# Scores and transposed probabilities of a windowed attention in one ring of four PSUM banks, with new order tables

### Which function is being tuned?

```python
def local_attention(q, k, v):
    b, h, n, d = q.shape
    w = n // WINDOW                                  # 4 windows of 128
    bq = q.reshape(b, h, w, WINDOW, d) * QK_SCALE
    ...
    bk, bv = (look_around(bk), look_around(bv))      # the window before and this one: 256 keys
    sim = jnp.einsum('bhwid,bhwjd->bhwij', bq, bk)
    mask = (i < j) | (i > j + WINDOW) | (j == -1)
    sim = jnp.where(mask, -jnp.finfo(sim.dtype).max, sim)
    attn = jax.nn.softmax(sim, axis=-1)
    out = jnp.einsum('bhwij,bhwjd->bhwid', attn, bv)
    return out.reshape(b, h, n, d)

def _layer(x, wqkv, qs, ksc, wo, lg, lb, w1, b1, w2, b2):
    qkv = shift_token(x) @ wqkv
    ...                                              # l2norm of q and k, rotary
    x = x + local_attention(q, k, v) @ wo
    h = layernorm(shift_token(x)) * lg + lb
    a, g = jnp.split(h @ w1 + b1, 2, axis=-1)
    return x + (a * gelu(g)) @ w2 + b2
```

### What does the change do?

The two banks sc and the two banks pt become one ring of four. Group g (two heads) has its scores, and later its transposed probabilities, in bank g % 4. A score step no longer waits for masks; it waits for the copies of the transposed probabilities that were in its two banks, those of the window before. A turn_p step waits only for its exponential. In ORDERS the two score steps of a window come next to each other on TensorE, before the turn_p steps (once with a fin between them, a step in which TensorE has no work). The positions of the feed-forward steps and the shifts of VectorE and ScalarE are new, and a shift can now name one window, group or chunk.

```diff
 ORDERS = [line.split() for line in """
-    qkv rope score:0 square_sum turn_p:0 score:1 norm rr turn_p:1 turn turn_p:2 turn_p:3 turn_r pv:0 pv:1 fin
-    score:0 qkv rope turn_p:0 score:1 rr turn_p:1 square_sum norm turn_p:2 turn_p:3 turn_r turn pv:0 pv:1 fin
-    score:0 qkv rope score:1 turn_p:0 rr turn_p:1 square_sum norm turn_p:2 turn_p:3 turn_r turn pv:0 pv:1 fin
-    score:0 score:1 rr qkv rope turn_p:0 square_sum turn_p:1 turn_p:2 turn_p:3 pv:0 norm pv:1 turn_r turn fin
+    qkv rope score:0 score:1 square_sum rr norm turn_p:0 turn_p:1 turn_p:2 turn_p:3 turn turn_r pv:0 pv:1 fin
+    score:0 score:1 qkv turn_p:0 rope rr turn_p:1 square_sum norm turn_r turn_p:2 turn_p:3 turn pv:0 pv:1
+    score:0 fin' score:1 qkv rr turn_p:0 rope turn_p:1 square_sum turn_p:2 turn_r turn_p:3 norm pv:0 turn pv:1 fin
+    score:0 score:1 turn_p:0 rr qkv turn_p:1 rope square_sum turn_p:2 turn_p:3 turn_r pv:0 norm pv:1 turn fin
 """.strip().split("\n")]
...
-FFN_AT = [4, 8, 12, 17, 18, 21, 24, 24, 24, 24, 25, 29, 33, 39, 39, 39, 39, 44, 44]
-TAIL_AT = [47, 47, 49]
+FFN_AT = [5, 8, 12, 18, 19, 21, 23, 23, 24, 26, 27, 31, 34, 39, 39, 39, 40, 44, 44]
+TAIL_AT = [47, 48, 49]
...
-VECTOR_LATER = dict(down=-2, fin=2, mean=-2, rope=1, rr=3, turn_p=1, value=-1, var=-3, wo=-1)
-SCALAR_LATER = dict(gate=1, gelu=1, norm=-2, qkv=1, rotate=2, score=2)
+VECTOR_LATER = {"down": -1, "fin": 6, "fin.0": 7, "fin.1": 5, "fin.2": 1, "fin.3": -3, "gate": 1, "gate.0":
...
+SCALAR_LATER = {"down": 1, "down.0": -8, "down.1": 6, "fin": -5, "fin.0": -13, "fin.1": 1, "fin.2": 0,
...
+def name_of(st):
+
+    return st["kind"] + "".join(f".{st[k]}" for k in ("w", "g", "c", "j") if st.get(k) is not None)
...
-            sc = [ps(f"sc{i}", [P, 2, 2 * P]) for i in range(2)]
-            pt = [ps(f"pt{i}", [P, 2, 2, P]) for i in range(2)]
+            sp_ = [ps(f"sp{i}", [P, 2, 2 * P]) for i in range(4)]
+            sc = [sp_[i][:, :, :] for i in range(4)]
+            pt = [sp_[i][:, :, :].rearrange("p h (k t) -> p h k t", k=2) for i in range(4)]
...
-                            wait(pe, masked, at(g, i, GRP))
+                            for par in range(2):
+                                wait(pe, pt_taken[par], at(g // 2, i, GRP // 2, 1, -1))
...
-                                    mm = pe.matmul(sc[par][:, hh, 0:n], qT[r, head // 2, :],
+                                    mm = pe.matmul(sc[(g + par) % 4][:, hh, 0:n], qT[r, head // 2, :],
...
                             pe.wait_ge(exp_done, at(g, i, GRP, 1, 1))
-                            wait(pe, pt_taken[g % 2], at(g // 2, i, GRP // 2))
...
-                                    mm = pe.transpose(pt[g % 2][:, hh, k, :], prob[:, g % 4, hh, k * P:(k + 1) * P],
+                                    mm = pe.transpose(pt[g % 4][:, hh, k, :], prob[:, g % 4, hh, k * P:(k + 1) * P],
```

More of the change, by code:

```diff
@@ L140, in out_steps, with place_of @@
     return [dict(kind="out", s=s, wins=list(wins))]
-FFN_AT = [4, 8, 12, 17, 18, 21, 24, 24, 24, 24, 25, 29, 33, 39, 39, 39, 39, 44, 44]
-TAIL_AT = [47, 47, 49]
-LAST_AT = [4, 8, 12, 17, 17, 21, 21, 22, 24, 25, 28, 29, 33, 37, 39, 39, 39, 44, 44, 47,
-           49, 49, 49, 53, 56, 64, 64, 64, 64, 64, 64, 64, 64, 64, 64, 64, 64, 64, 64, 64]
-LOAD_AT = [29, 36, 40]
-VECTOR_LATER = dict(down=-2, fin=2, mean=-2, rope=1, rr=3, turn_p=1, value=-1, var=-3, wo=-1)
-SCALAR_LATER = dict(gate=1, gelu=1, norm=-2, qkv=1, rotate=2, score=2)
+FFN_AT = [5, 8, 12, 18, 19, 21, 23, 23, 24, 26, 27, 31, 34, 39, 39, 39, 40, 44, 44]
+TAIL_AT = [47, 48, 49]
+LAST_AT = [6, 7, 12, 18, 22, 24, 24, 24, 25, 26, 26, 31, 34, 37, 39, 39, 40, 44, 44, 47, 50, 50, 51, 55, 57,
+           58, 58, 58, 59, 59, 61, 61, 61, 61, 61, 63, 63, 64, 64, 65]
+LOAD_AT = [28, 38, 42]
+VECTOR_LATER = {"down": -1, "fin": 6, "fin.0": 7, "fin.1": 5, "fin.2": 1, "fin.3": -3, "gate": 1, "gate.0":
+                -6, "gate.4": 0, "gate.5": 0, "gelu": -22, "hnorm": -3, "load": -3, "mean": -2, "norm.0": -3,
[8 rows of a table added]
+SCALAR_LATER = {"down": 1, "down.0": -8, "down.1": 6, "fin": -5, "fin.0": -13, "fin.1": 1, "fin.2": 0,
[10 rows of a table added]
+def name_of(st):
+    return st["kind"] + "".join(f".{st[k]}" for k in ("w", "g", "c", "j") if st.get(k) is not None)
 def own_order(steps, later):
-    at = sorted(range(len(steps)),
-                key=lambda n: (n + (0 if steps[n].get("fixed") else later.get(steps[n]["kind"], 0)), n))
-    return [steps[n] for n in at]
+    def place_of(n):
+        st = steps[n]
+        return n if st.get("fixed") else n + later.get(name_of(st), later.get(st["kind"], 0))
+    return [steps[n] for n in sorted(range(len(steps)), key=lambda n: (place_of(n), n))]
 def place(attention, other, where):
@@ L1348, in move_p @@
                 wait(eng, pv_done, at(g, i, GRP, 1, -3))
-                copy(pT[:, g % 4, :, 0:n, :], pt[g % 2][:, :, 0:n, :]).then_inc(pt_taken[g % 2], 1)
+                copy(pT[:, g % 4, :, 0:n, :], pt[g % 4][:, :, 0:n, :]).then_inc(pt_taken[g % 2], 1)
             with nc.Block() as block:
@@ L1753, in one @@
                                     ins = v.tensor_tensor_reduce(
-                                        prob[:, g % 4, hh, 0:n], sc[par][:, hh, 0:n], mask[:, w % 2, 0:n], -1.0, 3.0e38,
+                                        prob[:, g % 4, hh, 0:n], sc[g % 4][:, hh, 0:n], mask[:, w % 2, 0:n], -1.0, 3.0e38,
                                         ALU.add, ALU.min, nm[:, g % 4, hh:hh + 1])
```

### What did one profiled run look like?

The page is one execution under the profiler, slowest core; times in us unless marked ns, Lnnn a source line. Parts: engine busy times, 40 slices in busy tenths (PEclk is TensorE's granted clock), DMA queues, the critical chain, the costliest instruction groups (busy, mean ns, idle before and its releaser), DMA issues.

```text
span 1874.5 us, 28123 instructions
## 1 busy us (share of the span) xinstructions
PE 1720.6 (92%) x8536; PEld 1011.7 (54%) x8537; DVE 1081.5 (58%) x2991; ACT 916.7 (49%) x2195; POOL 171.2 (9%) x281
## 2 busy tenths in 40 slices
PE   5879997779999999999999999999999999999996
PEld 2548885455555555555555555545555555555564
DVE  7763332465665666556656665566565655565652
ACT  2213332456464646454646464546464646464642
POOL 5023342110020002000200020002000000000000
PEclk8759998789999999999999999999999999999999
DMA  7714443110010011000100110001001000000000
GB/s 232 281 40 131 123 122 77 57 35 12 1 35 1 1 34 35 23 13 1 35 1 1 34 35 23 13 1 35 1 1 35 12 23 1 1 1 1 1 23 12
DMA packets 59107, 72.31 MB, mean 39 GB/s; under 512 B 16644, under 2 KB 44888, under 8 KB 58840
## 3 DMA queue, kind: packets, MB, share of 16 engines
q1 hardware_dynamic: 50088, 58.77, 9.6%
q0 software_dynamic: 5376, 10.76, 2.3%
q10 hardware_dynamic: 3504, 1.06, 0.2%
HBM read 50.64 MB, written 19.92 MB: 38 GB/s over the span
## 4 chain that ended last, share of the span: by engine, by line
PE 69%; DVE 7%; issue 5%; ACT 1%; DMA 0%; DVEq 0%; POOL 0%; ACTq 0%; another core or an unknown queue 0%; POOLq 0%
PE pj L1447 17%; PE pj L1535 16%; PE pj L1541 7%; PE pj L1513 6%; PE sc L1470 6%; PE ob L1496 4%; PE pt L1481 4%; PE pj L1455 2%; PE pj L1437 1%; DVE pT L1349 1%; PE pj L1505 1%; DVE swapped L1724 1%; PE pj L1519 1%; PE pj L1547 1%; PE pj L1523 1%
## 5 line engine op out<-in xcount | busy, mean ns | idle before, releaser
L1447 PE MATMUL pj<-wqkv,xT 128*128 128x512 f32 x768 | 347.6, 603 | 5.9 <-issue 5.9
L1535 PE MATMUL pj<-xsq,w 128*128 128x512 f32 (+3 forms) x748 | 318.2, 574 | 6.5 <-DVE hid L1814 4.5
L1616 ACT ACTIVATE prob<-prob,nm 128x256 f32<-128x256 f32 (+1 forms) x512 | 240.5, 471 | 123.1 <-DVE nm L1753 118.3
L1753 DVE CUSTOM_DVE_ANT_0 prob<-sc,mask 128x256 f32<-128x256 f32 (+1 forms) x512 | 170.0, 386 | 132.4 <-issue 132.4
L1447 PEld LDWEIGHTS pj<-wqkv,xT 128*128 128x128 f32 x768 | 145.0, 192 | 183.2 <-issue 181.5
L1535 PEld LDWEIGHTS pj<-xsq,w 128*128 128x128 f32 (+1 forms) x748 | 135.6, 188 | 150.8 <-issue 145.3
L1719 DVE TENSOR_TENSOR direct<-qkraw,tabs 128x1024 f32<-128x1024 f32 x64 | 78.5, 1226 | 132.6 <-ACT qkraw L1587 132.6
L1481 PEld LDWEIGHTS pt<-ident,prob 128*128 128x128 f32 x896 | 105.0, 141 | 91.6 <-issue 65.3
L1481 PE MATMUL pt<-ident,prob 128*128 128x128 f32 x896 | 127.2, 276 | 23.8 <-DVE pT L1349 18.5
L1470 PE MATMUL sc<-kT,qT 64*128 64x256 f32 (+1 forms) x1024 | 132.2, 377 | 14.1 <-DVE nm L1753 14.1
L1541 PE MATMUL pj<-hid,w 128*128 128x512 f32 (+3 forms) x340 | 140.5, 568 | 1.2 <-DVE hid L1814 1.2
(11 more groups left out here) (307 smaller groups left out, 2258.7 us busy)
## 6 DMA issues: line engine op xcount, KB each, us to landing
w1x<-w_folded SPq DMA_DIRECT2D x72, 128.0 KB
slots_y<-yt SPq DMA_DIRECT2D x36, 256.0 KB
x1tok<-in_x_dram SPq DMA_DIRECT2D x10, 512.0 KB, 6.6
w1m<-in_L_ffn_w_dram SPq DMA_DIRECT2D x8, 512.0 KB, 5.7
w2m<-in_L_ffn_w_dram SPq DMA_DIRECT2D x8, 512.0 KB, 8.6
x_after_moe<-x1tok SPq DMA_DIRECT2D x8, 512.0 KB
x1out<-x_after_moe SPq DMA_DIRECT2D x8, 512.0 KB
out_dram<-x1out SPq DMA_DIRECT2D x7, 512.0 KB, 2.9
```

The source lines that it names most:

```text
L1447: mm = pe.matmul(o[:, :], xs(s, c, w * P, P), wqkv[:, l, c, k * INNER:(k + 1) * INNER], start=(c == 0), stop=(c == DC - 1))
L1535: mm = pe.matmul(o[0:P if j == NJ - 1 else HJ[j], 0:tn], cols, h[:, c, t0:t1], start=(c == 0), stop=(c == DC - 1))
L1616: ins = a.activation(prob[:, g % 4, hh, 0:n], prob[:, g % 4, hh, 0:n], ACT.Exp, bias=nm[:, g % 4, hh:hh + 1], scale=-1.0, accum_out=rs[:, ...
L1753: ins = v.tensor_tensor_reduce(prob[:, g % 4, hh, 0:n], sc[par][:, hh, 0:n], mask[:, w % 2, 0:n], -1.0, 3.0e38, ALU.add, ALU.min, nm[:, g ...
```

### What were the times without the change?

| | |
|---|---|
| time, median of 3 | 1869.44 us (1864.21 to 1869.96) |
| the profiled execution, its span | 1874.5 us |
| TensorE busy | 1720.6 us (92%) |
| VectorE busy | 1081.5 us (58%) |
| ScalarE busy | 916.7 us (49%) |
| GpSimd busy | 171.2 us (9%) |
| chain that ended last | TensorE 69%, VectorE 7%, issue 5%, ScalarE 1% |

### Faster or slower?

The edit saved 1.8% of the run time.

The kernel after took 1832.9 us (median of 4 runs, 1832.18 to 1836.2) and the kernel before, timed beside it, 1867.48 us. The ratio is 0.982 with a 95% interval of 0.9806 to 0.9833: 34.6 us faster. The two profiled executions are 40.1 us apart (spans of 1874.5 and 1834.4 us). That is more than the gain, since the profiled execution of the kernel before was longer than every timed one of it (at most 1872.87 us in all runs of it).

A forecast was written before the change was run, and what follows sets the result against it. The prediction took TensorE to set the time, so only its idle time and time between blocks could be won. Its terms, 18.5 + 11 + 3 + 7 - 8 = 31 us saved, gave 1838 us, range 1816 to 1868 us.

The forecast's parts named there:

- The sum: TensorE's waits and the time between its blocks: 18.5 + 11 + 3 + 7 - 8 = 31 us gained.
- only idle time or time between blocks could be won: TensorE sets the time, busy 344 of 360 us; gain only where it idles or loses time between matmul blocks.
- Saving of one change of shape a window: Two adjacent score steps on TensorE save one change of matmul shape; 7 us over 64 windows.
- a third of 0.34 us: Share saved of the part of a 1.07 us score step that weight loads (0.73 us) do not fill.
- the 18.5 us before the transposes: TensorE's 15 waits for the copy that frees a pt bank, read as last windows of sections; all counted as gone.
- half of the 22.4 us before pv: TensorE's 30 waits before pv for a copy that is data; 11 us counted as gone, through sooner copies.
- the 14.1 us before the scores: TensorE's 9 waits for the mask that frees an sc bank; 3 us won, as turn_p:0 then waits instead.
- The 8 us set aside for new waits: Waits for data elsewhere on TensorE that the new order tables may add; 8 us taken off the gain.
- The way to a slower kernel: VectorE and ScalarE late, TensorE waits 0.8 us more in 64 windows: 51 against 40 us, 1881 us; slower by over 0.3%: 0.13.

### Why was the prediction right, and where its steps were wrong?

The forecast was 1838 us, and the kernel took 1832.9 us. The direction and the size held, the size in part by luck. The sum took 24.5 us off TensorE's waits (with 8 us set aside for new ones), and idle time fell by 19.8 us, but by other waits than named. It took 7 us off the time between blocks, and busy time fell by 20.3 us.

The main cause of the gain: with four banks in a ring the two score steps of a window can run as one block of 16 matmuls, and that block and its neighbours cost TensorE less, while the order tables and shifts drawn up for it let VectorE and ScalarE deliver on time. TensorE's busy time fell by 20.3 us (1720.6 to 1700.3) for the same 8536 matmuls and its idle time by 19.8 us (153.9 to 134.1), together the 40.1 us between the profiled executions. Neither the ring nor the tables does it alone: the ring with the old tables took 1869.75 us, the new tables with the old banks 1986.3 us, beside 1867.4 us before.

The way from the kernel before to the kernel after, step by step. The last four columns are of the profiled execution in us: score and transpose blocks from 340 us on, time lost to the clock in 20 us slices from 340 to 1780 us.

| kernel | median, us | TensorE busy | idle | score and transpose blocks | lost to the clock |
|---|---|---|---|---|---|
| before | 1867.4 | 1720.6 | 153.9 | 235.8 | 14.4 |
| the ring alone | 1869.75 | 1728.2 | 146.0 | 230.2 | 25.4 |
| and the scores adjacent on TensorE | 1858.15 | 1701.2 | 149.4 | 216.6 | 19.2 |
| and the new order of the last window | 1854.69 | 1695.5 | 150.2 | 216.5 | 17.2 |
| and the other tables and shifts: after | 1832.9 | 1700.3 | 134.1 | 216.1 | 15.2 |

So the half that is busy time comes with the adjacent scores (13.6 us of the 19.7 us of blocks) and in part with the ring (5.6 us). Most of the half that is idle time (16.1 us) comes with the last step, the tables and shifts.

- **That only idle time or time between blocks could be won** was right. TensorE stayed the engine that sets the time, 92% busy before and 93% after.
- **Saving of one change of shape a window, sized at 7 us, was too small by a factor of two to three.** I took a third of 0.34 us for each of 64 windows. Two lone score steps took 2.14 us to the next block and an adjacent pair 1.93 us, 0.2 us less; the transposes ahead of a lone step took 0.53 instead of 0.44 us, and the wide block behind it 1.82 instead of 1.72 us. So the third was too small, and the neighbours were left out. The 64 was too large: nine pairs stood side by side before (with a wait for masks between the two), and six still do not after. The score blocks and the transposes together fell by 19.7 us. The test: the ring with the old tables, changed only so that on TensorE the scores stand adjacent, took 1858.15 us against 1869.75 us without that. The page "TensorEngine Tiling (Array Packing)" of the Trainium skill, section "Key Properties", says that a change of tiling mode drains TensorE. That agrees with the 0.2 us and the 0.1 us on either side; which part of them is drain no run separates.
- **That four banks would remove the 18.5 us before the transposes and half of the 22.4 us before pv was wrong as a term.** The waits for banks did vanish. But behind them stood a wait for data: VectorE's copies of the transposed probabilities, behind 2.3 us of sums in its fixed order. With the ring alone the wait before pv grew from 22.4 to 49.7 us, TensorE lost 11 us more to the clock, and the kernel gained nothing. I had put the 22.4 us before pv into the last windows, where only 12.0 us of it stood; there it grew to 28.0 us in the kernel after. The 10.4 us that did go, nearly the 11 us of the sum, were waits in the first window of each section, of which the prediction did not speak: that is luck. They are still there in every kernel with the ring and the old tables, and gone with the new order tables, with the new shifts and with the old.
- **That little of the 14.1 us before the scores would be won (3 us)** was about right if the waits that came in its place are set against it: those of the transposes for probabilities grew from 4.1 to 12.9 us, which leaves 5.3 us. It is also what the new order of the last window showed, put onto the ring with adjacent scores: 11.4 us less before pv, 10.1 us more before the transposes, idle time 149.4 and 150.2 us. In the last windows as a whole, 44.6 us of waits for masks, banks and copies became 38.2 us of waits for probabilities and copies. So little was won where the sum had placed nearly all of its gain in waits.
- **The 8 us set aside for new waits of the new tables had the wrong sign.** From the ring with adjacent scores and the new order of the last window (1854.69 us) to the kernel after (1832.9 us) only the other lines of the tables and the shifts differ; idle time fell from 150.2 to 134.1 us, of which 10.4 us are the waits in the first windows. The tables need the new shifts for it: with the ring and the new order tables but the old shifts the kernel took 1877.57 us. The waits before pv were then 28.0 us, as in the kernel after, but TensorE waited 32.9 us more in all, above all for VectorE's steps of the projections and of the feed-forward block.
- **The way to a slower kernel** (engines late because of their orders) is real: putting the second score step of three windows in four behind the next wide block, on TensorE alone, gave 1887.58 us, with VectorE idle at the late mask and the sums behind it late. The new orders avoid it.

The parts do not add up to one another: the scores' adjacency gave 11.6 us put into the old tables and cost 55 us taken out of the new ones. What is open: of the last 21.8 us (1854.69 to 1832.9), the profiled executions show 11.3 us. One of them was the shortest of its four runs, at a granted clock of 0.964 where the others had 0.958 to 0.961, and the other the longest of its four, at 0.961. So at least part of the rest is clock; how much, no trace of the other runs shows. Why the ring alone lost more to the clock than the kernel before is open too, and which single entry of the shift tables matters was not tried.

### What carries over to other kernels?

Here a wait for a free buffer was not worth its length, since a wait for data stood right behind it (32.6 us of bank waits gone, 27.3 us of waits for copies come, and no gain): before giving it another buffer, look at when the engine that empties the buffer reaches that step, and what stands ahead of it in its order. On a TensorE that is over 90% busy, count how often small blocks of another tile shape stand alone between wide ones; joining two was worth 0.2 us and about 0.1 us at a neighbour each time, 11.6 us of 1870 for 55 pairs. When one engine's order changes, the orders of those that serve it have to be drawn up with it, or the gain turns to loss (1877.57 against 1832.9 us).

### What did the runs show of the hardware that was not expected?

- A score block (64 rows by 128) costs about 0.2 us beyond its matmuls, whether it has 8 of them (1.07 us) or 16 (1.93 us). The transposes ahead of one take about 0.1 us more (0.53 against 0.44 us), and so do the four wide matmuls behind one (1.82 against 1.72 us).
- The granted clock can halve for some 3 us after waits as short as 1.10 and 1.84 us with 1.1 us of matmuls between them: 0.50 for 2.81 us with the ring alone, but 1.00 behind the same waits with the scores adjacent besides. It had begun to fall in the second wait (0.88 over its 1.84 us). Of the 67 slices of 20 us from 440 to 1780 us, 10 had a clock below 0.99 with the ring alone, 6 with the scores adjacent besides, 3 in the kernel after and none in the kernel before.
- Within one kernel the runs with the lower granted clock are the longer ones. With ring and adjacent scores, 1852.32 and 1856.63 us stand at 0.961 and 0.960, and 1859.67 and 1862.09 us at 0.957. The difference of 0.004 is 7 us of 1855 (an estimate), most of the spread.
